# Early scores across the batch branch, a later root seed, and a rearranged start of a graph attention kernel

## The edit

Three scores of a batch (`EARLY`) are issued by TensorE before the branch: those of batch b+1 between the last three lifts of batch b, with their own semaphore `early`, and with one half of a values block of batch b among them. The first batch's three go out once its stacks are in. The seed of the root is made at units 62 to 64 instead of 47 to 49. At the start, weights are loaded by SyncE's and ScalarE's queues, three DMAs each; SyncE issues the first edges only when the weights have landed; the bias load moves behind the edges on SyncE's queue. The first `other_st` reads move from ScalarE's queue to SyncE's, between the second and third mask transpose. ScalarE runs one small exponential before its first copy. Left out of the diff: two semaphore declarations.

```diff
--- before.py
+++ after.py
@@ -78,6 +78,7 @@
 VALUES_LAG = 2
 HW = W // 2
 LIFT_LAG = 3
+EARLY = 3
 ORDER = (("s", 0), ("l", 0), ("s", 1), ("l", 1), ("v", 0), ("s", 2), ("l", 2), ("s", 3), ("l", 3), ("v", 1))
@@ -89,7 +90,7 @@
 FINISH_AT = (None, 16, 18, 34, 44)
 Y_STEPS = 4
 Y_AT = {5: (0, 1), 6: (2, 3)}
-ROOT_AT = 47
+ROOT_AT = 62
 MASKS_AT = ({0: 0, 1: 1, 2: 2, 3: 3}, {3: 0, 4: 1, 5: 2, 6: 3}, {1: 0, 2: 1, 3: 2, 4: 3})
 SPLITS_AT = ({10: (0, 1), 11: (2,)}, {0: (3,), 1: (4,), 2: (5,)}, {})
@@ -229,6 +232,14 @@
                                          parts_dram[k, c0:c0 + HF, :].rearrange("(i r d) n -> r d i n", r=RG, d=D)[r]
                                          ).then_inc(stacks_in, 16)
+        def load_weights(engine, k):
+            rows = slice(k * F, (k + 1) * F)
+            for c, w in enumerate((w_self, w_other)):
+                engine.dma_start(w_proj[rows, k, c * HF:(c + 1) * HF].rearrange("f (h d) -> f h d", h=H),
+                                 w.rearrange("h f d -> f h d")).then_inc(weights_in, 16)
+            engine.dma_start(w_val[rows, k * HF:(k + 1) * HF].rearrange("f (h d) -> f h d", h=H),
+                             w_feat.rearrange("h f d -> f h d")).then_inc(weights_in, 16)
+
         def batches(batch):
             for b in range(B):
                 batch(b, b % 2, first=b == 0, last=b == B - 1)
@@ -267,9 +278,18 @@
             sp.sem_inc(stored[1], 32)
             sp.wait_ge(x_pads, XB)
             load_x(0, 0)
+            sp.wait_ge(w_zeros, 2)
+            load_weights(sp, 1)
+            sp.wait_ge(weights_in, 96)
             for j in range(SJ):
                 load_edges(0, 0, j)
+            sp.dma_start(bias_rep[:, :],
+                         bias.rearrange("a b h d -> (a b) (h d)").broadcast_to([P, HF])).then_inc(bias_in, 16)
             for j in range(SJ):
+                if j == 2:
+                    for k in range(2):
+                        sp.wait_ge(parts_out[k], 16)
+                        read_rows(sp, other_st[0], k, OTHER_PART, HF)
                 sp.wait_ge(mask_made, j + 1)
                 turn(0, 0, j)
             sp.wait_ge(x_in, 32)
@@ -281,6 +301,7 @@
             def large_scores(b, par):
                 sp.wait_ge(stacks_in, at(b, 16 * STACK_DMAS, 16 * STACK_DMAS))
+                sp.wait_ge(early, at(b, EARLY, EARLY))
                 if b == 0:
                     sp.wait_ge(first_taken, XT_ROUNDS + NS)
                 for h in range(H):
@@ -577,6 +598,11 @@
                 pe.wait_ge(expd, at(b, VB, v + 1))
                 (wide_scores if large else scores)(v, par, True).then_inc(scored, 1)
+            def early_score(v, b, par):
+
+                pe.wait_ge(expd, at(b, VB, v + 1))
+                scores(v, par, True).then_inc(early, 1)
+
             def lift(k, b, par, large):
                 pe.wait_ge(masked, at(b, LB, k + 1))
@@ -626,6 +652,7 @@
                 else:
                     pe.sem_inc(big_scored, MAXIMA)
                     pe.sem_inc(big_turned, 1)
+                    pe.sem_inc(scored, EARLY)
                 for n in range(GB):
                     for op, i in ORDER:
                         v, g = n * UNITS + i, n - VALUES_LAG
@@ -639,7 +666,8 @@
                                 k = v // SV
                                 pe.wait_ge(numer_free, at(b, NS, k + 1))
                                 out_round(use(b, (OUT_PLACE_LAST if last else OUT_PLACE)[k]))
-                            score(v, b, par, large)
+                            if large or v >= EARLY:
+                                score(v, b, par, large)
                         elif op == "l":
                             k = n * LIFTS + i - LIFT_LAG
                             if k >= 0:
@@ -647,16 +675,25 @@
                         elif g >= 0:
                             for q, half in value_blocks(g, i):
                                 values(q, b, par, half)
-                        elif not first:
+                        elif not first and n + i > 0:
                             values(GB + g, b - 1, 1 - par, i)
-                for k in range(LB - LIFT_LAG, LB):
-                    lift(k, b, par, large)
+                if not last:
+                    pe.wait_ge(stacks_in, at(b, 16 * STACK_DMAS, 32 * STACK_DMAS))
+                for k in range(LIFT_LAG):
+                    if not last:
+                        if k == 2:
+                            values(GB - VALUES_LAG, b, par, 0)
+                        early_score(k, b + 1, 1 - par)
+                    lift(LB - LIFT_LAG + k, b, par, large)
             starts = []
             def batch(b, par, first=False, last=False):
-                pe.wait_ge(stacks_in, at(b, 16 * STACK_DMAS, 16 * STACK_DMAS))
+                if first:
+                    pe.wait_ge(stacks_in, 16 * STACK_DMAS)
+                    for k in range(EARLY):
+                        early_score(k, 0, 0)
                 pe.wait_ge(safe_ready, at(b, 1, 1))
                 small = pe.value_load(safe[par][0:1, 0:1], min_val=0, max_val=1)
                 starts.append(nc.cur_bb)
@@ -688,17 +725,9 @@
             act.sem_inc(numer_free, 1)
             act.wait_ge(w_zeros, 2)
-            for k in range(2):
-                rows = slice(k * F, (k + 1) * F)
-                act.dma_start(w_proj[rows, k, 0:HF].rearrange("f (h d) -> f h d", h=H),
-                              w_self.rearrange("h f d -> f h d")).then_inc(weights_in, 16)
-                act.dma_start(w_proj[rows, k, HF:2 * HF].rearrange("f (h d) -> f h d", h=H),
-                              w_other.rearrange("h f d -> f h d")).then_inc(weights_in, 16)
-            for k in range(2):
-                act.dma_start(w_val[k * F:(k + 1) * F, k * HF:(k + 1) * HF].rearrange("f (h d) -> f h d", h=H),
-                              w_feat.rearrange("h f d -> f h d")).then_inc(weights_in, 16)
-            act.dma_start(bias_rep[:, :],
-                          bias.rearrange("a b h d -> (a b) (h d)").broadcast_to([P, HF])).then_inc(bias_in, 16)
+            load_weights(act, 0)
+            act.wait_ge(pads, 1)
+            nc.scalar.activation(nwt[:, 0:1], ones[:, 0:1], ACT.Exp).then_inc(exp_ready, 1)
             def take_xT(src, r):
                 return nc.scalar.copy(xT[:, 3 * r:3 * r + 3, :], src[:, 0:3 * P].rearrange("f (j n) -> f j n", n=P))
@@ -762,7 +791,6 @@
             for k in range(2):
                 act.wait_ge(parts_out[k], 16)
                 read_rows(act, self_st[0], k, SELF_PART, 0)
-                read_rows(act, other_st[0], k, OTHER_PART, HF)
             def batch(b, par, first=False, last=False):
                 for v in range(VB):
@@ -789,6 +817,7 @@
         def _(dve):
             dve.sem_inc(big_read, 2)
             dve.sem_inc(pv_done, PROBS)
+            dve.memset(ones[:, :], 1.0).then_inc(pads, 1)
             for p in range(XB):
                 dve.memset(x_sb[p][64:P, NT - 1, :], 0.0).then_inc(x_pads, 1)
             for w in (w_proj[:, :, :], w_val[:, :]):
@@ -799,7 +828,7 @@
                 dve.memset(vals[p][:, :, :, D:D + 1], 1.0).then_inc(vals_init, 1)
             for m in (norm, row_max, row_tmp):
                 dve.memset(m[:, :], 0.0).then_inc(pads, 1)
-            dve.memset(ones[:, :], 1.0).then_inc(pads, 1)
+            dve.wait_ge(exp_ready, 1)
             def norms(buf, r, n, flags):
                 dve.wait_ge(misc_full, n)
@@ -855,12 +884,15 @@
                 dve.wait_ge(big_turned, at(b, 1, 1))
                 nc.vector.tensor_copy(max_rows[:, :], z[0:MAXIMA, 0, 0:P]).then_inc(big_parts, 1)
-            def relu_mask(v, b, par):
+            def relu_mask(v, b, par, large):
                 st, c = v // SV, v // UNITS % NT
                 bank = z[:, v % BUFS, 0:WIDTH[st]]
                 if v % SV == 0:
                     dve.wait_ge(mask_in, at(b, NS * TURNS, (st + 1) * TURNS))
-                dve.wait_ge(scored, at(b, VB, v + 1))
+                if v < EARLY and not large:
+                    dve.wait_ge(early, at(b, EARLY, v + 1))
+                else:
+                    dve.wait_ge(scored, at(b, VB, v + 1))
                 nc.vector.scalar_tensor_tensor(bank, bank, FLOOR, maskT[(par + st) % 2][:, c, 0:WIDTH[st]],
                                                ALU.max, ALU.mult).then_inc(masked, 1)
@@ -916,7 +948,7 @@
                     dve.sem_inc(big_max, MAXIMA + NT)
                     dve.sem_inc(big_parts, PARTS)
                 for v in range(VB):
-                    relu_mask(v, b, par)
+                    relu_mask(v, b, par, large)
                     if v - PREP_LAG in PREP_AT[VALS_ROUNDS:] and not last:
                         n = PREP_AT.index(v - PREP_LAG)
                         norms(1 - par, n - VALS_ROUNDS, use(b, PREP_PLACE[n]), 3 * (b + 1))
```

More of the change, by code:

```diff
@@ L177, in gat_layer @@
         scored = sem("scored")
+        early = sem("early")
         masked = sem("masked")
@@ L195, in gat_layer @@
         x_pads = sem("x_pads")
```

(1 more changed line is left out.)

## The program it belongs to

```python
feats = einsum('bnf,hfo->bhno', h, kernel)
f_self = einsum('bnf,hfd->hbnd', h, attention_kernel)
f_other = einsum('bnf,hfd->hbdn', h, attention_kernel_2)
scores = einsum('hbnd,hbdm->hbnm', f_self, f_other)
masked = a_h * scores
masked = where(masked >= 0, masked, 0.2 * masked) / sqrt(16)
masked = masked + where(a_h == 0, -1e9, 0.0)
attn = softmax(masked, axis=-1) * where(a_h == 0, 0.0, 1.0)
node_features = relu(einsum('bhnm,bhmo->bhno', attn, feats) + bias)
x = layernorm(x + node_features)    # eps 1e-5, over the 64 features
```

## The kernel as it stood

| | |
|---|---|
| median of 3 runs | 839.91 us (839.79 to 840.04) |
| profiled execution, its own time | 838.31 us |
| its span | 836.6 us |
| TensorE busy | 769.3 us (92%) |
| VectorE busy | 736.5 us (88%) |
| ScalarE busy | 670.4 us (80%) |
| GpSimd busy | 312.6 us (37%) |
| largest group on VectorE, masking, 1152 times | 696.0 us, mean 676 ns |
| idle of VectorE before it, mostly for TensorE's scores and lifts | 63.0 us |

### Its profile

The page is one execution under the profiler, slowest core; times in us unless marked ns, Lnnn a source line. Parts: engine busy times, 40 slices in busy tenths (PEclk is TensorE's granted clock), DMA queues, the critical chain, the costliest instruction groups (busy, mean ns, idle before and its releaser), DMA issues.

```text
span 836.6 us, 18749 instructions
## 1 busy us (share of the span) xinstructions
PE 769.3 (92%) x7260; PEld 251.7 (30%) x7260; DVE 736.5 (88%) x1337; ACT 670.4 (80%) x1293; POOL 312.6 (37%) x423
## 2 busy tenths in 40 slices
PE   4299999999999999999999999999999999999991
PEld 3133233322323332332333223332233333233330
DVE  2298998899988999899988999889998899899991
ACT  1289898888978887888878888788897888798881
POOL 3024513433515246154332454253361534522133
PEclk9699999999999999999999999999999999999996
DMA  9896597258982588756983569815888458853100
GB/s 248 200 286 119 201 238 192 72 98 237 231 213 62 148 179 233 186 114 199 176 198 122 114 216 260 206 50 95 236 225 213 96 149 160 230 155 58 16 20 21
DMA packets 195726, 135.39 MB, mean 162 GB/s; under 512 B 177488, under 2 KB 177488, under 8 KB 195632
## 3 DMA queue, kind: packets, MB, share of 16 engines
q1 hardware_dynamic: 192800, 131.65, 63.7%
q10 hardware_dynamic: 2832, 2.49, 1.6%
HBM read 87.79 MB, written 9.36 MB: 116 GB/s over the span
## 4 chain that ended last, share of the span: by engine, by line
PE 69%; DVE 22%; ACT 2%; DMA 2%; issue 2%; ACTq 1%; POOL 1%; POOLq 0%; DVEq 0%
PE z L560 33%; PE numer L592 29%; DVE z L864 18%; PE misc L495 3%; ACT probs L775 2%; PE misc L535 2%; PE misc L501 1%; DMA w_val<-in_L_gnn_kernel 1%; PE misc L488 1%; DVE vs L889 1%; ACTq L228 1%; DVE nwt L891 1%; DMA other_st<-parts_dram 1%; PE z L495 1%; DVE norm L807 0%
## 5 line engine op out<-in xcount | busy, mean ns | idle before, releaser
L864 DVE SCALAR_TENSOR_TENSOR z<-z,maskT 128x512 f32<-128x512 f32 (+1 forms) x1152 | 696.0, 676 | 63.0 <-PE z L560 62.0
L775 ACT ACTIVATE probs<-z 128x512 f32<-128x512 f32 (+1 forms) x1152 | 623.2, 591 | 130.6 <-PE z L560 112.7
L560 PE MATMUL z<-self_st,other_st 64*128 64x512 f16 (+1 forms) x2304 | 413.1, 381 | 36.1 <-DVE z L864 15.0
L592 PE MATMUL numer<-probs,vals 128*32 128x256 f32 (+1 forms) x4608 | 359.6, 388 | 0.6
L560 PEld LDWEIGHTS z<-self_st,other_st 64*128 64x128 f16 x2304 | 113.6, 93 | 357.4 <-ACT probs L775 207.3
L369 POOL TENSOR_SCALAR mask<-edges 128x1500 int16<-128x1500 f32 x96 | 138.6, 1444 | 42.4 <-DMA edges<-in_adj 35.3
L592 PEld LDWEIGHTS numer<-probs,vals 128*32 128x32 f32 x4608 | 93.9, 108 | 159.1 <-ACT probs L775 83.7
L403 POOL TENSOR_TENSOR sums<-sums,rden 128x256 f32<-128x256 f32 x24 | 14.9, 622 | 308.9 <-DVE rden L875 308.9
L422 POOL TENSOR_SCALAR mean<-mean 128x4 f32<-128x4 f32 x24 | 5.5, 228 | 126.7 <-DVE mean L878 126.7
L394 POOL TENSOR_TENSOR part<-proj,part 128x512 f16<-128x512 f32 x21 | 23.8, 1158 | 0.0
L495 PE MATMUL misc<-xT,w_proj 128*128 128x512 f32 (+1 forms) x56 | 23.7, 525 | 0.0
(11 more groups left out here) (64 smaller groups left out, 218.8 us busy)
## 6 DMA issues: line engine op xcount, KB each, us to landing
edges<-in_adj SPq DMA_DIRECT2D x88, 750.0 KB, 6.0
parts_dram<-part SPq DMA_DIRECT2D x14, 384.0 KB, 4.6
self_st<-parts_dram SPq DMA_DIRECT2D x56, 96.0 KB, 3.3
other_st<-parts_dram SPq DMA_DIRECT2D x56, 96.0 KB, 4.0
edges<-in_adj SPq DMA_DIRECT2D x8, 468.8 KB
x_sb<-in_x SPq DMA_DIRECT2D x8, 352.0 KB
out<-cent SPq DMA_DIRECT2D x8, 352.0 KB
maskT<-mask SPq DMA_TRANSPOSE x96, 4.2
```

What stands on the lines that cost most here:

```text
L560: return nc.tensor.matmul(z[:, v % BUFS, 0:WIDTH[st]], other_st[par][rows, h // RG, c * P:(c + 1) * P], self_st[par][rows, h // RG, st * W ...
L592: m = nc.tensor.matmul(numer[h * OW:(h + 1) * OW, cols], vals[par][:, c, h, :], probs[:, g % PROBS, h, cols], start=c == 0 and half == 0, ...
L775: nc.scalar.activation(slot, bank, ACT.Exp, scale=LOW).then_inc(expd, 1)
L864: nc.vector.scalar_tensor_tensor(bank, bank, FLOOR, maskT[(par + st) % 2][:, c, 0:WIDTH[st]], ALU.max, ALU.mult).then_inc(masked, 1)
```

## A guess before measuring

VectorE, ScalarE and TensorE were taken to run almost level, with TensorE nearly full. Start 7.5, boundaries 10 and seed 8 us sum to 25.5 us, taken as 24.5 for TensorE's limit: 815.5 us, range 808 to 824 us.

## On the chip

New time over old: 0.9706, so faster.

The changed kernel takes 814.75 us (median of 4 runs, 813.65 to 817.07) against 839.85 us before on the same chip: a ratio of 0.9706, 95% interval 0.9684 to 0.9727. The profiled execution took 814.75 us with a span of 813.0 us; before, its span was 836.6 us, so the two profiles differ by 23.6 us.

A forecast was written before the change was run, and what follows sets the result against it.

The forecast's parts named there:

- a start of 7.5 us: From kernel start to VectorE's first masking: earlier weights and stack reads on two queues were to save 7.5 us.
- two other terms: At seven batch boundaries, 10 us from early scores; at the root's seed, 8 us from making it later.
- The boundary of batches: Between batches: three scores in front remove most of VectorE's 1.73 us wait, about 1.4 us at seven boundaries, 10 us.
- The seed: At the root's seed: moved to where GpSimd idles, saving VectorE about 1.8 us per batch, counted as seven times 1.1, 8 us.
- The steps up to the projections: At the start: weights ahead of the edges on two queues bring projections near 7.6 us, 8 us earlier.
- masks last, near 31 us: At the start: with later edges and two transposes behind eight stack reads, the masks come in last, near 31 us.

## Review

### Why the prediction was right, and where not

The time was forecast as 815.5 us (808 to 824 us) and is 814.75 us. The direction and the sum held, but the sum of 25.5 us was made of a start of 7.5 us that did not come, and two other terms that were too small. That the errors cancelled is luck.

**The main cause.** VectorE lost two stalls in each batch, and in the profile TensorE's clock stopped dropping with them. With the old start put back and the rest of the change kept the kernel took 812.61 us, against 840.05 us for the kernel before on the same chip: the early scores and the later seed are worth the whole gain, and the new start nothing. With only the seed of the inverse root put back to unit 47 the kernel took 831.34 us; with only the early scores taken out, 830.33 us. So with either of the two left out some 16 us are lost. In the two profiles, 23.6 us apart, the boundaries of batches gave 9.1 us, the drops of the clock 4.7 us and the seed 10.9 us, and the start took 1.0 us back.

**The boundary of batches: right in kind, too small.** The prediction took a wait of 1.73 us, removed at about 1.4 us a boundary, for 10 us. The step from a batch's last masking to the next one's first shrank from 2.37 to 0.56 us, 12.6 us in seven. TensorE takes 0.56 us of each back in the sixteen units behind it (11.26 us against 10.70 us where the clock is full; less in the last batch). That leaves 9.1 us, close to the forecast. The missing term is the clock: before, four boundaries in the profile were followed by a few microseconds at 0.50 of TensorE's clock, 1.2 GHz instead of 2.4 GHz, and the sixteen units then took 11.9 to 12.0 us instead of 10.7 us in three full batches. The last batch had the fourth drop. Together they cost 4.7 us. After the change there is no such drop between the start and the end. The boundary brought 12.64 + 1.12 = 13.8 us in all.

**The seed: right in cause, wrong in what TensorE gives back.** The prediction put the stall of two tiny operations (1.13 and 1.02 us) down to the masks that GpSimd was making, allowed 1.8 us a batch, cut it to 1.1 us because TensorE is nearly full, and counted seven. The stall cost its full length, 1.81 us between units 47 and 70 (16.62 to 14.81 us). Nothing was taken back: behind the stall TensorE itself waits for VectorE (0.74 us ahead of its next score, with the seed put back). It came in six batches, not seven: in the last batch GpSimd's masks had ended at 756.01 us, ahead of the seed at 757.74 us, and the old place cost 0.16 us there too. The cause is shown by the last batch and by two runs. With the seed put back to unit 47 the two operations took 1.14 and 1.02 us again; with it at unit 53, just behind the last mask, 0.16 us each, and the kernel took 815.35 us, the same as at 62 within the spread of its runs. In the kernel before, each of the first two operations ended when a mask instruction of GpSimd ended: at 169.60 and 171.13 us, where three masks of 1.44 us each, from 166.61 us on, ended at 168.05, 169.57 and 171.10 us. The Trainium skill, "SBUF — State Buffer", section "SBUF: two separate sides", tells of a port pair that GpSimd shares with VectorE instructions in a two-port mode or with two SBUF inputs; the one that starts first holds it for its whole length, and the other is blocked. The trace agrees: 1.13 and 1.02 us beside a running mask, 0.16 us without, while the masking, with one input in PSUM, took 0.69 us either way. It does not show the ports themselves.

**What the stalls did to the clock was not foreseen.** The two do not add: 16.6 and 15.6 us lost alone, 27.4 us together on the same chip (with the old start). The stalls as such are some 10.9 us for the seed and 9.1 us for the boundary. The profiles show where a part of the rest lies. With the early scores alone taken out, the profiled execution (828.64 us) is 13.9 us above the changed kernel's: 8.9 us of boundaries, two drops of 1.5 us each, and a start that was 2.1 us longer up to its sixteenth unit. With the seed alone put back it has one drop, behind a seed (17.83 us instead of 16.62 us for the stretch), and it is the fastest execution of five; what makes the other four 5 to 8 us slower is not shown. With both stalls, as before, the profile has four drops, all at boundaries. Which stall brings a drop is not settled: TensorE idles 1.05 us at each seed and 1.13 to 1.20 us at each boundary that has no early scores, and of these 26 stalls in three profiles seven were followed by one.

**The start: wrong.** The steps up to the projections came as forecast, even earlier: projections at 6.82 us (forecast 7.6). The step that failed is "masks last, near 31 us": they did come last, but the first masking was at 39.07 us, 0.17 us later than before. The forecast could hold only if each transpose took what it had taken before (four issues in 8.94 us) and the stack reads cost no more than their issue. In the changed kernel the parts took 8.4 us to land instead of 3.0 us, while the four edge loads issued ahead of them were still in flight, and the stack reads and the last two transposes fell together. The last two transposes took 12.57 us to issue. DMA issues of the kernel before (queue, operation, count, KB each, median us to landing):

```profile
parts_dram<-part ACTq DMA_DIRECT2D x2, 384.0 KB, 3.0
self_st<-parts_dram ACTq DMA_DIRECT2D x8, 96.0 KB, 3.8
```

The same of the changed kernel:

```profile
parts_dram<-part ACTq DMA_DIRECT2D x2, 384.0 KB, 8.4
self_st<-parts_dram ACTq DMA_DIRECT2D x8, 96.0 KB, 8.7
```

And windows of both, the kernel before first, from the first edge loads to the first masking:

```profile
3.00:39.00 36.00, 11.05 (x41) 6.82 (x40) 6.24 (x19) 7.86 (x16) 5.78 (x4) 0.83 0.98 225
```

```profile
6.00:39.00 33.00, 6.58 (x30) 3.44 (x28) 3.73 (x11) 6.40 (x15) 5.77 (x4) 0.64 1.04 217
```

The DMA engines were busy for 0.98 of this stretch before and 1.04 after (the count can pass 1, so both are read as full). By this reading x, edges, parts, stack reads and transposes all have to pass, and an earlier projection only moves the reads into the transposes. It is argued and not shown. Full engines moved anything from 399 GB/s at 1.02 (6 to 12 us before) to 127 GB/s at 1.02 (24 to 30 us after), so the share alone gives no time for the bytes. Putting the transposes in front of the stack reads gave a first masking at 41.03 us. 750 KB of extra load gave 41.08 us, but without any extra load the same start had it at 36.44, 38.83, 39.07 and 40.98 us in four profiles. The second queue saves issue time and no more; the Trainium skill, "DMA: Bandwidth & Descriptors", section "Issuing engines are not separate DMA queues", says that DMAs of all issuing engines run on the same 16 DMA engines, and the trace agrees: issues done 7.3 us sooner, first score at 36.56 us instead of 38.21 us.

What the old start has that makes it 2 us better is 1.04 us at the first masking, which lies within that spread, and 0.81 us in the sixteen units behind it. These have a cause that the traces show. The second load of x stands behind the transposes on SyncE's queue. It now went out at 37.03 us instead of 19.15 us, and TensorE waited for it among the first scores of the changed kernel:

```profile
37.03 0.58 SPq L250 DMA_DIRECT2D x_sb<-in_x  x1
```

```profile
41.17 0.90 PE L509 MATMUL misc<-ident,x_sb 128*128 128x128 f32 x3 [0.74 <-DMA x_sb<-in_x]
```

VectorE then idled 1.09 us behind its fourth masking, where it had idled 0.27 us. With the transposes in front the load went out at 33.80 us and the first masking came late, so nothing waited for it, and the sixteen units took 10.30 us.

### What to carry to other kernels

Read a stall of the pacing engine together with what it does to TensorE. A stall of 1.81 us per batch cost its full length at the seed and 1.25 us at the boundary, and in part of the cases 0.9 to 1.5 us more through TensorE's clock. A tiny VectorE operation whose time is seven times that of its fastest instance is waiting for something: look which GpSimd instruction ends with it, and move it behind that one; six units were as good as fifteen. Before reordering transfers of a start, add up the DMA share up to the first compute: where it is near 1, as here, do not count an earlier piece as a gain, since what comes last may not move. And look which small load a new order leaves at the end of a queue.

### What the runs showed that was not expected

TensorE's granted clock fell to half after short idle stretches in the middle of a run at 92% busy: at a boundary of the kernel before it idled 1.14 us between 229 and 232 us, and had 0.50 of its clock from there to 235 us. Not each such stretch brings a drop: the same 1.13 to 1.20 us of idle stood at all seven boundaries, and four had one. In the six profiles with early scores none of the 42 boundaries, at about 0.5 us of idle, had one.

One and the same start, up to the first masking, took 36.44, 38.83, 39.07 and 40.98 us in four profiles. An experiment on the start needs more than one profile per side, or a difference above this spread of 4.5 us.

Issuing a mask transpose on SyncE's queue took 1.5 to 3.4 us in the first 50 us before, and one took 9.06 us in the changed kernel while stack reads were in flight. The chain of waits of the changed kernel's start (start us, length us, what):

```profile
24.41 3.47 SPq L265
...
27.93 9.06 SPq L265
```
